# A two-layer vision kernel: normalisation roots on GpSimd, a shorter start of the last stage, and a convolution split four and four with a paired last turn

**Trace summary.** One profiled execution on the slowest core, in us unless ns is written; L12 is line 12 of the kernel. 1 busy time (PEld: TensorE's weight loads), 2 busy tenths in 40 slices (PEclk: granted clock), 3 DMA queues, 4 the chain that ended last, 5 costly groups with the idle time before them and its releaser, 6 DMA issues. The chain is left out here.

```text
span 4464.1 us, 52762 instructions
## 1 busy us (share of the span) xinstructions
PE 3656.6 (82%) x17898; PEld 2171.4 (49%) x17898; DVE 3177.9 (71%) x3830; ACT 1908.6 (43%) x3187; POOL 1944.7 (44%) x1167
## 2 busy tenths in 40 slices
PE   4677876787677857787868999999968896999968
PEld 3333333334333333334546777777755453666622
DVE  6799969997899879995763333333346597888855
ACT  4544454445544554441222223232227574444435
POOL 4199926996399719991450000000026464222200
PEclk9799988999899989998878999999989997999989
DMA  4166735675367506675877666666648223333321
GB/s 143 46 214 222 209 106 168 215 217 166 95 222 220 146 24 218 218 204 188 291 265 254 237 243 233 228 243 237 236 157 288 79 74 108 87 95 92 86 79 64
DMA packets 357858, 771.81 MB, mean 173 GB/s; under 512 B 107715, under 2 KB 208503, under 8 KB 353975
## 3 DMA queue, kind: packets, MB, share of 16 engines
q1 hardware_dynamic: 336614, 689.45, 48.6%
q0 software_dynamic: 16128, 66.07, 4.1%
q10 hardware_dynamic: 4944, 14.22, 0.8%
HBM read 616.03 MB, written 153.80 MB: 172 GB/s over the span
## 5 line engine op out<-in xcount | busy, mean ns | idle before, releaser
L825 POOL TENSOR_TENSOR c_cb<-c_h,c_cb 128x768 f32<-128x768 f32 x576 | 1028.3, 1811 | 38.7 <-DVE c_h L798 33.4
L719 PE MATMUL c_py<-c_cb,ss2d_ident 128*128 128x512 f32 (+1 forms) x2304 | 874.4, 514 | 4.3 <-POOL c_cb L825 4.1
L719 PEld LDWEIGHTS c_py<-c_cb,ss2d_ident 128*128 128x128 f32 x2304 | 423.8, 198 | 391.7 <-issue 334.9
L1673 POOL DMA_INDIRECT g_ye<-yd,l_yat x72 | 77.9, 1082 | 993.5 <-DVE g_eps L1588 973.2
L798 DVE TENSOR_TENSOR_SCAN c_h<-c_a,c_carry,c_pb 128x768 f32<-128x768 f32 x288 | 510.4, 1801 | 0.0
L1387 PE MATMUL m_ph<-m_xt,m_wt 128*128 128x256 f16 x4212 | 482.6, 274 | 4.5 <-DMA m_wt<-wsp 3.9
L740 ACT ACTIVATE c_a<-ss2d_dt,ss2d_aneg 128x768 f32<-128x768 f32 x432 | 402.5, 933 | 192.8 <-DVE c_h L798 170.3
L1435 ACT ACTIVATE m_act_out<-m_ph,m_b 128x256 f32<-128x256 f32 x468 | 196.5, 471 | 656.5 <-PE m_ph L1387 656.5
L705 PE MATMUL c_pb<-ss2d_bc,ss2d_sel 96*64 96x512 bf16 (+3 forms) x1152 | 234.4, 354 | 296.1 <-DVE c_h L798 247.7
L1401 PE MATMUL m_py<-m_wt,m_hh 128*128 128x384 f16 x1872 | 462.7, 326 | 0.0
L1387 PEld LDWEIGHTS m_ph<-m_xt,m_wt 128*128 128x128 f16 x4212 | 410.8, 98 | 57.0 <-issue 4.2
(11 more groups left out here) (324 smaller groups left out, 6633.4 us busy)
## 6 DMA issues: line engine op xcount, KB each, us to landing
m_wt<-wsp SPq DMA_DIRECT2D x78, 2304.0 KB, 8.6
c_cb<-cd SPq DMA_DIRECT2D x384, 384.0 KB, 4.1
c_cb<-cd SPq DMA_DIRECT2D x384, 192.0 KB, 4.0
c_bb<-cd SPq DMA_DIRECT2D x96, 384.0 KB, 4.9
xs<-a_zero SPq DMA_DIRECT2D x75, 384.0 KB, 4.5
c_bb<-cd SPq DMA_DIRECT2D x96, 192.0 KB, 4.1
o_wc<-in_wm POOLq DMA_DIRECT2D x24, 768.0 KB, 10.2
wsp<-o_ws POOLq DMA_DIRECT2D x24, 768.0 KB, 7.6
```

The lines of the kernel that those rows point to most:

```text
L719: ins = nc.tensor.matmul(py[:, top:end], ident[:, :], cb[m % CBUFS][:, top:end], start=False, stop=n == NS - 1)
L825: nc.gpsimd.tensor_tensor(cb[m % CBUFS][:, :], h[m % HBUFS][:, :], cb[m % CBUFS][:, :], ALU.mult).then_inc(weighed, 1)
```

**Old kernel.**

| what | value |
|---|---|
| time, median of 3 runs (lowest to highest) | 4459.34 us (4456.18 to 4459.55) |
| the profiled execution: its time, its span | 4465.9 us, 4464.1 us |
| mean granted TensorE clock, of full speed | 0.927 |
| busy PE, DVE, ACT, POOL | 3656.6, 3177.9, 1908.6, 1944.7 us |
| convolution stage, first and last projection matmul start | 3493.8 and 3730.2 us |
| there, 3640 to 3660 us: busy PE, DVE, ACT, POOL | 18.52, 19.58, 13.80, 10.55 us |
| one VectorE tap, one VectorE addition, one GpSimd addition (128x1152) | 1422, 1361, 2635 ns |
| weight block of a turn, from issue to landing, median | 4.7 us |
| gate stage, 3400 to 3420 us: busy PE, DVE, ACT, POOL | 17.38, 13.31, 14.73, 15.12 us |

**Reference program.**

```python
x = x + _L1_conv_ref(_ln_c(x), ...)          # layer 1, eps 1e-6 in _ln_c
t = _to_tokens(x)
t = t + _L1_ffn_ref(_ln_t(t), ...)           # eps 1e-5 in _ln_t
...
def _L1_conv_ref(x, W_in, W_conv, b_conv, dt_bias, A_log, D_param, gamma, beta, W_out):
    ...
    zxbcdt = xf @ W_in
    z, xBC = zxbcdt[..., :D_INNER], zxbcdt[..., D_INNER:D_INNER + CONV_DIM]   # 768 and 800 channels
    ...
    xBC = conv_general_dilated(xBC, W_conv, ..., feature_group_count=CONV_DIM) + b_conv   # 3x3, depthwise
    xBC = silu(xBC)
    ...
def _L1_ffn_ref(x, c_fc_1, c_fc_2, c_proj_1, c_proj_2):
    h = gelu(x @ kron(c_fc_1, c_fc_2).T, approximate=False)
    return h @ kron(c_proj_1, c_proj_2).T
```

**Patch.** In the gate stage and the last stage the root on ScalarE and the reciprocal on VectorE become one power of -0.5 on GpSimd. In the last stage the first tokens are loaded ahead of the weights, the splitting of the weights goes from VectorE to ScalarE and GpSimd, and VectorE reduces the first group before it looks at the second. In the convolution stage the seventh block's 32 channels of both images are put into one turn (13 turns instead of 14; the projection of that turn adds the products of both images' weights), and the taps are split four on VectorE and four by way of ScalarE and GpSimd.

```diff
 # gate stage
+                chain.wait()
+                nc.vector.tensor_scalar(var[:, :], mv[:, :, 1], 1e-6, None, ALU.add).then_inc(var_ready, 1)
+                dve.wait_ge(rstd_ready, g + 1)
+                for t in range(GT):
+                    ins = nc.vector.tensor_scalar(xn[u][:, t, :], xin[u][:, t, :], mv[:, t, 0:1], rstd[:, t:t + 1], ALU.subtract, ALU.mult)
+                ins.then_inc(normed, 1)
...
             for g in range(NG):
                 u = g % 2
+                pool.wait_ge(var_ready, g + 1)
+                if g:
+                    pool.wait_ge(normed, g + CREDIT)
+                nc.gpsimd.tensor_tensor(rstd[:, :], var[:, :], root[:, :], ALU.pow).then_inc(rstd_ready, 1)
                 if g + 2 < NG:
-                    pool.wait_ge(summed, g + 1)
                     gather(g + 2, u)
                 pool.wait_ge(high_ready, g + 1)
...
-            def root(g):
-                act.wait_ge(var_ready, g + 1)
-                nc.scalar.activation(std[:, 1, :], std[:, 0, :], ACT.Sqrt, bias=epst[:, :]).then_inc(std_ready, 1)
...
 # convolution stage
+    PE_TAPS, DVE_TAPS, ACT_TAPS = (0,), (1, 2, 3, 4), (5, 6, 7, 8)
...
-        TURNS = CT * IMAGES
+        TURNS = (CT - 1) * IMAGES + 1
...
                 if ct + 1 < CT:
                     sp.wait_ge(projected, (turn + 1) * GI)
-                    sp.dma_start(wct[b][:, :, :], w["w_x"][ct + 1]).then_inc(w_in[b], 16)
+                    sp.dma_start(wct[b][:, :, :], w["w_x"][ct + 1 if ct + 2 < CT else ct + 1 + b]).then_inc(w_in[b], 16)
                 sp.wait_ge(active, 2 * turn + 2)
-                sp.dma_start(xbc[ct, :, b * L:(b + 1) * L], out[b][:, :]).then_inc(stored[b], 16)
...
+                if ct < CT - 1:
+                    sp.dma_start(xbc[ct, :, b * L:(b + 1) * L], out[b][:, :]).then_inc(stored[b], 16)
+            for i in range(IMAGES):
+                sp.dma_start(xbc[CT - 1, 0:BC, i * L:(i + 1) * L], out[0][i * BC:(i + 1) * BC, :]).then_inc(stored[0], 16)
...
+                of = (b,) if ct < CT - 1 else range(IMAGES)
                 if q == 0:
-                    pe.wait_ge(w_in[b], ct * 16 + 16)
+                    for i in of:
+                        pe.wait_ge(w_in[i], ct * 16 + 16)
...
+                terms = [(i, d) for i in of for d in range(DC)]
+                for n_term, (i, d) in enumerate(terms):
+                    ins = nc.tensor.matmul(pi[n % 2][:, 0:G], wct[i][:, d, :], xn[:, d, i * L + q * G:i * L + (q + 1) * G],
+                                           start=n_term == 0, stop=n_term == len(terms) - 1)
...
 # last stage
+            sp.dma_start(xin[0][:, :, :], x_g[0]).then_inc(x_in[0], 16)
+            sp.dma_start(fc2[:, :], w["fc2"]).then_inc(fc2_in, 16)
+            sp.dma_start(fc1[:, :], w["fc1"]).then_inc(fc1_in, 16)
+            for tile, src in ((ident[:, :], c["ident"]), (pj1[:, :, :], w["pj1"]), (pj2[:, :], w["pj2"])):
                 sp.dma_start(tile, src).then_inc(loaded, 16)
...
             statistics(0, 0, 0, 0)
+            dve.wait_ge(fc2_in, 16)
+            reduce(0, 0, 0)
             statistics(1, 0, 1, 1)
-            reduce(0, 0, 0)
+            dve.wait_ge(loaded, 48)
             statistics(2, 0, 2, 0)
             reduce(1, 1, 1)
...
+            def take_root(g):
+                pool.wait_ge(var_ready, g + 1)
+                if g >= 2:
+                    pool.wait_ge(reduced, g - 1)
+                nc.gpsimd.tensor_tensor(rstd[g % 2][:, :], var[g % 2][:, :], root[:, :], ALU.pow).then_inc(rstd_ready, 1)
...
+            take_root(0)
+            pool.wait_ge(rstd_ready, 1)
+            pool.wait_ge(split, 2)
+            low = slice(KR, 2 * KR)
+            nc.gpsimd.tensor_tensor(fc1p[low, :], fc1[low, :], fc1p[low, :], ALU.subtract).then_inc(split, 1)
+            pool.wait_ge(split, 4)
+            for g in range(1, NG):
+                take_root(g)
...
+            act.wait_ge(fc1_in, 16)
+            nc.scalar.activation(fc1p[:, :], fc1[:, :], ACT.Copy, scale=W_SCALE).then_inc(split, 1)
+            act.wait_ge(split, 1)
+            nc.scalar.activation(fc1[:, :], fc1[:, :], ACT.Copy, scale=W_SCALE).then_inc(split, 1)
+            act.wait_ge(loaded, 48)
+            nc.scalar.copy(ident16[:, :], ident[:, :]).then_inc(split, 1)
...
-                if not isinstance(g, int) or g + 3 < NG:
-                    root(g + 3, 1 - u)
```

More of the change, by code:

```diff
@@ L1540, in mamba_gate @@
     with Stage(nc, "g") as s:
-        ident, epst = s.sb("ident", [P, P]), s.sb("eps", [P, 1])
+        ident = s.sb("ident", [P, P])
         wz = s.sb("wz", [P, DC, ZD])
@@ L1551, in mamba_gate @@
         stats, mv = s.sb("stats", [P, GT, 6]), s.sb("mv", [P, GT, 2])
-        std, rstd = s.sb("std", [P, 2, GT]), s.sb("rstd", [P, GT])
+        var, root, rstd = s.sb("var", [P, GT]), s.sb("root", [P, GT]), s.sb("rstd", [P, GT])
         pt = s.ps("pt", [P, DC, BANK])
@@ L1555, in mamba_gate @@
         x_in, sz_out, y_in, x2_out = ([s.sem(f"{x}{u}") for u in range(2)] for x in ("x_in", "sz_out", "y_in", "x2_out"))
-        (loaded, eps_set, var_ready, std_ready, normed, steps, turned, copied, z_ready, gated, high_ready, low_ready, w_split, held, kept, act_held,
-         dt_out, summed, sum_steps, sp_held) = (s.sem(x) for x in "loaded eps_set var_ready std_ready normed steps turned copied z_ready gated high_ready "
+        (loaded, root_set, var_ready, rstd_ready, normed, steps, turned, copied, z_ready, gated, high_ready, low_ready, w_split, held, kept, act_held,
+         dt_out, summed, sum_steps, sp_held) = (s.sem(x) for x in "loaded root_set var_ready rstd_ready normed steps turned copied z_ready gated high_ready "
                     "low_ready w_split held kept act_held dt_out summed sum_steps sp_held".split())
@@ L1587, in _ @@
         def _(dve):
-            nc.vector.memset(epst[:, :], 1e-6).then_inc(eps_set, 1)
             dve.sem_inc(normed, CREDIT)
@@ L1595, in _ @@
             nc.vector.tensor_tensor(wl[:, :, :], wz[:, :, :], wh[:, :, :], ALU.subtract).then_inc(w_split, 1)
-            chain, sum_chain = Chain(dve, steps, NORM_STEPS), Chain(dve, sum_steps, 1)
+            chain, sum_chain = Chain(dve, steps, 2 * GT), Chain(dve, sum_steps, 1)
             def norm(g, i, u):
@@ L1618, in norm @@
                 dve.wait_ge(turned, free(g))
-                norm_steps(dve, chain, xin[u], stats, mv, std, rstd, xn[u], var_ready, std_ready, g,
-                           held).then_inc(normed, 1)
+                for t in range(GT):
+                    chain.mark(nc.vector.bn_stats(stats[:, t, :], xin[u][:, t, :]))
+                chain.wait()
+                settle(dve, held)
+                for t in range(GT):
+                    chain.mark(nc.vector.bn_aggr(mv[:, t, :], stats[:, t, :]))
+                chain.wait()
+                nc.vector.tensor_scalar(var[:, :], mv[:, :, 1], 1e-6, None, ALU.add).then_inc(var_ready, 1)
+                dve.wait_ge(rstd_ready, g + 1)
+                for t in range(GT):
+                    ins = nc.vector.tensor_scalar(xn[u][:, t, :], xin[u][:, t, :], mv[:, t, 0:1], rstd[:, t:t + 1], ALU.subtract, ALU.mult)
+                ins.then_inc(normed, 1)
             norm(0, 0, 0)
@@ L1667, in _ @@
             pool.sem_inc(low_ready, CREDIT)
+            nc.gpsimd.memset(root[:, :], -0.5).then_inc(root_set, 1)
+            pool.wait_ge(root_set, 1)
             def gather(g, u):
@@ L1693, in _ @@
                 act.sem_inc(sz_out[u], 16)
-            act.wait_ge(eps_set, 1)
-            def root(g):
-                act.wait_ge(var_ready, g + 1)
-                nc.scalar.activation(std[:, 1, :], std[:, 0, :], ACT.Sqrt, bias=epst[:, :]).then_inc(std_ready, 1)
             def copy(g, i, u):
@@ L1724, in _ @@
             for u in range(2):
-                root(u)
                 copy(u, 0, u)
@@ L1729, in _ @@
                     g = i * 2 + u
-                    root(g + 2)
                     gates(g, i, u)
@@ L1777, in _ @@
                     sp.wait_ge(projected, (turn + 1) * GI)
-                    sp.dma_start(wct[b][:, :, :], w["w_x"][ct + 1]).then_inc(w_in[b], 16)
+                    sp.dma_start(wct[b][:, :, :], w["w_x"][ct + 1 if ct + 2 < CT else ct + 1 + b]).then_inc(w_in[b], 16)
                 sp.wait_ge(active, 2 * turn + 2)
-                sp.dma_start(xbc[ct, :, b * L:(b + 1) * L], out[b][:, :]).then_inc(stored[b], 16)
-            for b in range(IMAGES):
-                sp.wait_ge(stored[b], 16 * CT)
+                if ct < CT - 1:
+                    sp.dma_start(xbc[ct, :, b * L:(b + 1) * L], out[b][:, :]).then_inc(stored[b], 16)
+            for i in range(IMAGES):
+                sp.dma_start(xbc[CT - 1, 0:BC, i * L:(i + 1) * L], out[0][i * BC:(i + 1) * BC, :]).then_inc(stored[0], 16)
+            sp.wait_ge(stored[0], 16 * (CT + 1))
+            sp.wait_ge(stored[1], 16 * (CT - 1))
         @block.gpsimd
@@ L1806, in project @@
                 n = turn * GI + q
```

(55 more changed lines are left out.)

**After the run.** The kernel now needs 0.54% more time.

The changed kernel takes 4481.94 us (median of 6, 4475.98 to 4493.77) against 4457.82 us (median of 6) for the kernel before: a ratio of 1.0054, 95% interval 1.0043 to 1.0065, so 24.1 us (0.5%) slower. The profiled execution after took 4481.0 us with a span of 4479.2 us.

A forecast was written before the change was run, and what follows sets the result against it. It took VectorE and a TensorE-ScalarE loop to bound the convolution stage (17.20 us per turn), GpSimd to nearly fill the gate stage, TensorE to bound the last stage. +19 - 4 - 5 = +10 us gave 4469 us, range 4456 to 4482.

The forecast's parts named there:

- ring: Convolution stage: loop of tap matmuls, projections, copy, three products, SiLU, next tap matmuls; 17.20 us per turn, 1.49 us TensorE wait.
- two terms: Convolution stage after the change, from the first SiLU: ten turns at 19.1 us, and 54 us behind them.
- VectorE's relief: Convolution stage: VectorE, busy 19.58 us in 20, is freed of one 1.42 us operation per half.
- The turn: Convolution stage: each turn goes from 17.20 to 19.1 us, with TensorE waiting; GpSimd's additions of 15.8 us fit.
- the two lengthenings: Convolution turn: fourth ScalarE product adds about 1.18 us; other half's product delays second tap matmuls about 0.7 us.
- The end of the stage: Convolution stage's 54 us behind ten turns; paired last turn adds some 12 us of TensorE, late weights about 8 us.
- One more product at the start of the stage: Convolution stage's start: one more product, included in the stage's +19 us.
- The gate stage: Gate stage: two table loads and a root leave ScalarE, GpSimd nearly full; 0.3 us per group and ends, -4 us.
- ScalarE's relief: Gate stage: two table loads and a root leave ScalarE; 0.3 us per group expected.
- The last stage, by its start: Last stage, TensorE-bound once running: tokens first and moved weight splitting bring the second group's turned block 5 us sooner.
- the old stage: Convolution stage before the change, from the first SiLU on: 12 x 17.2 + 21 = 227 us.

**Why the prediction was right in direction and too small.**

The main cause of the 24.1 us: the fourth product on ScalarE lengthens a ring between ScalarE and TensorE, because ScalarE's fixed order has the SiLU that TensorE waits for behind the products. With only the split of taps put back to five and three, the convolution stage took 272.2 us instead of 300.7 (the kernel 4457.2 us); with the split alone made in the kernel before it took 299.2 instead of 269.6; and with the four-and-four split kept but both SiLUs moved ahead of the products it took 256.2 us (the kernel 4442.1 us), 36.0 of the 44.5 us saved lying in the ten turns.

The prediction gave 4469 us with a range of 4456 to 4482; measured were 4481.94, inside by 0.06 us, which is luck: in the convolution stage two terms were together 13.4 us too small. Slower was forecast, +10 us, and +24 came. Point by point:

- *TensorE and ScalarE wait for each other in a ring that the fourth product lengthens, so VectorE's relief is worth nothing.* Right. TensorE's wait grew from 1.49 to 2.63 us and VectorE fell from 19.58 to 14.33 busy us in 20. ScalarE starts its operations in the order in which they are written: in the trace of the changed kernel the addition that one SiLU needs had ended 7.6 us before that SiLU started, which stood behind two copies and four products. The Trainium skill's page "TensorE: Matmul & The Clock Gate" (section "Architectural detail: the array is 16× 32×32, not 1× 128×128") calls the queues of ScalarE and VectorE strictly first in, first out; the trace agrees for ScalarE, with these 7.6 us.
- *The turn: 19.1 us forecast, 19.84 measured.* The mechanism was right, the term mis-sized. The forecast had the two lengthenings (1.18 us of product, 0.7 us at the second half; measured 1.15 and 0.77), and with TensorE kept busy by unused matmuls in the wait the turn is indeed 19.12 us. The term that it put at nothing is TensorE's clock: behind the wait of 2.63 us six matmuls took up to 3.87 us instead of 2.17, and the granted clock was 0.91 in one 20 us stretch and 0.93 over 180 us. That is 7.2 us over ten turns. Weight loads behind the wait follow one another at 0.64 us, later at 0.32. The Trainium skill's page "TensorE: Matmul & The Clock Gate" (section "Part 1: The HAM clock gate") says that the clock has two levels, 1.2 and 2.4 GHz, and that the lower is the default, which activity lifts; the trace agrees on the factor of two between them. The forecast took every matmul at its old length although it forecast a longer wait ahead of it. The trace of the kernel before held one warning: at the end of the stage, behind a wait of 3.26 us, six matmuls took 2.81 us instead of 2.17.
- *The end of the stage, behind the ten turns (to the end of the last SiLU): 54 us forecast, 60.0 measured.* That the paired turn's second weight block comes late was foreseen (8 us; TensorE stood 7.95). Not foreseen was again the slow clock behind it (24 matmuls in 10.47 instead of 7.90 us) and, at the last taps, behind a wait of 4.57 us (4.18 us instead of 2.10, which made VectorE wait 1.55 us). These are some 4 of the 6 us; where the other 2 us lie is open, as the forecast gives no parts of its 54 us. With the block issued early the stage was 12.8 us shorter, 10.7 us of that by the block.
- *One more product at the start of the stage, +1 us.* Right: the first SiLU came 37.1 us after the stage's first load instead of 36.1.
- *The gate stage: -4 us forecast, -1.6 measured.* GpSimd was named as the limit, but 0.3 us per group were still expected from ScalarE's relief. There was none in the steady groups: GpSimd's power took 0.89 us and filled the wait of 1.01 us that it had to spare, and a group takes 11.4 us before and 11.3 after. The gain is at the end: from the tenth group's subtraction to the eleventh's, with no more rows to gather, GpSimd took 8.55 us instead of 11.37. The start lost 1.1 us of it, the first subtraction coming 28.4 us after the stage's first load instead of 27.3.
- *The last stage, by its start: -5 us forecast, -4.3 measured.* Right: the second group's turned block was copied 23.5 us after the stage's first load instead of 28.3. One reading was off without an effect on the sum: the splitting of weights ahead of it took 3.60 us on the chain (0.88, 0.97 and 1.75), not 3.38.

Together the misses in the turns (7.4 us), the end (6.0 us), the gate (2.4 us) and the last stage (0.7 us), less 1.4 us by which the forecast had the old stage too short and 0.6 us of scan, come to 14.5 us; forecast and result lie 14 us apart. No run changed the gate stage or the last stage alone, so these two terms are read from the traces only.

**What to carry to other kernels.**

When work moves from a full engine to one with idle time, ask where in that engine's program order it lands: an engine that was busy 13.8 us in 20, as ScalarE here, can still be on the path, if what others wait for stands behind the new work. Look for the wait that is already there (here 1.49 us of TensorE for SiLU) and try to move the released result ahead before adding work in front of it; here that turned a loss of 0.5% into a gain of 0.3%. And price a longer wait of TensorE twice: once as the wait, once as the slower matmuls that can follow it (here 1.92 us and 0.72 us a turn).

**What the hardware did that was not expected.**

- A wait of 1.49 us once a turn left TensorE's matmuls at full speed (granted clock 1.00 from 3500 to 3740 us of the kernel before); a wait of 2.63 us in the same loop slowed those behind it in eight of ten turns; a wait of 2.10 us, with the first SiLU alone moved ahead, slowed them in six turns (3.33 us in one) and not in four (2.17 us). The length of the wait alone does not decide it: at the end of the stage a wait of 3.41 us, in the changed kernel with five and three taps, left six matmuls at 2.17 us, and one of 3.26 us in the kernel before was followed by 2.81 us. What decides it was not tried.
- GpSimd's power of -0.5 on 128x3 elements took 0.85 to 0.89 us in the gate stage and mostly 1.12 us in the last stage.
- One small VectorE operation lasted until a GpSimd operation beside it ended: in the start of the last stage a 128x96 scaling, otherwise 0.21 us, took 1.59 us and ended within 0.1 us of GpSimd's 3.25 us subtraction, while the reduction just before it, beside the same subtraction, took its usual 1.35 us. That is 1.4 us of the last stage's start. The cause was not tested.
